# Second layer's attention weights and modulation rows made during the first layer's routed experts, and no elementwise work on GpSimd

## Chip, core and metric

One core of a Trainium2 chip runs the whole program in one launch. The metric is the device time of one execution in microseconds (us), as the median of several. The engines are TensorE (PE), VectorE (DVE), ScalarE (ACT), GpSimd (POOL) and SyncE (SP); SP, ACT and POOL also start DMAs, each on a queue of its own, in the order of their programs.

## What is computed

Two layers, each an attention and a feed-forward part behind an adaptive layer norm, on x of 4 sequences x 1024 tokens x 256, all in fp32. Each layer has six modulation rows per sequence, made from a condition c (4 x 256), and two of them are gates held away from zero:

```python
mod = (silu(c) @ wmod).reshape(4, 6, 1, 256)
sa, ca, ga, sb, cb, gb = (mod[:, i] for i in range(6))
ga = (2 * (ga >= 0) - 1) * maximum(abs(ga), 0.25)      # gb likewise
h = layernorm(x) * (1 + ca) + sa;  x = x + ga * attention(h)
h = layernorm(x) * (1 + cb) + sb;  x = x + gb * feed_forward(h)
```

The first layer's attention is a linear one with a memory, its feed-forward part two routed experts (1024 wide, top 1) and a shared one. The second layer's attention works in overlapping windows of 64 tokens with 16 heads; the attended rows are cut to the first 1024, so that only the first 544 tokens are projected. Its feed-forward part is 16 routed SwiGLU experts (top 2, capacity 640 rows each) and a shared SwiGLU expert, and its output is h + shared(h) + routed(h).

## The kernel before

Four stages follow one another, each a block in which the five engines run their own instruction streams and meet at semaphores.

1. **Layer 0** (to 345 us of the span): weights are split into a high and a low part (fp32r pairs), attention of chunk c+2, the norm of c+1 and the shared expert of c run interleaved in steps i = 0 to 7 of TensorE's loop. `out_b(c + 1)` (output projection, waits for ACT's a_combT) stands at i = 2 ahead of `up(c, 2)`. Tokens are scattered by expert into a DRAM table.
2. **Routed experts of layer 0** (345 to 548): 17 pairs of 128-token tiles, per pair 8 hidden steps h; per step ACT makes relu and the high part, VectorE the low part (ring `hidh2`, `hidl2` of six slots), and TensorE does up(n+1) and down(n-1). VectorE adds the bias, SP stores rows to `ffn_out`.
3. **layer1_attention** (548 to 870). SP loads `W_qkv`, `wmod` and seven small weights (L1338, L1340). POOL gathers the first layer's feed-forward rows of chunk c from `ffn_out` (`gather`, four indirect DMAs a chunk, L1363), and they are multiplied by the gate `gbrow0` and added to x (`ffn_add`): chunks 0 and 1 on VectorE (L1524, L1526), 2 to 7 on POOL (L1368, L1370). Eight chunks of 4 x 128 rows go through `turn(c)`: in turn c the engines do projections, scores, softmax and values of chunk c, the output of chunk c-1 and the second norm, modulation and router logits of chunk c-2, while ACT and VectorE also cut the window of chunk c+1 and, in the first turns, norm chunk c+2. The order within a turn is written out by hand per engine. Only five chunks need the first norm.
   - `rows(name, j)` (L150) makes a modulation row, spread over 128 partitions by 8 matmuls of 256 columns for each of two sequences' halves (16 in all): ga ahead of turn 0, gb, sb and cb in turn 0. VectorE's `gate` (three operations) makes ga and gb from two of them; with ga, `wog` (gated W_out) and `bog` (gated bias) are made ahead of turn 0.
   - POOL adds the gated bias `bog` to x (`bias`, L1388), and for chunk c-2 computes gb x h + x (`route`, L1394, L1396), which SP stores as `x_residual`; ACT's `keep` then copies h over x. POOL also does the power (-0.5) of every norm (L222).
   - ACT zero-fills the table of routed rows in DRAM by four DMAs of 2580 KB (`clear(i)`, L1485): one at the end of turns 0 and 1, two at the end of turn 2.
4. **shared_and_routing and experts** (870 to 1309): the shared expert runs in 8 units of 512 tokens, whose `mix` on VectorE multiplies by gb (L2230) and adds the stored stream (L2233); POOL scatters h by slot. Then the 16 experts.

A turn's end on ACT, as written before:

```python
if isinstance(c, int) and c < 3:
    clear(c)
    if c == 2:
        clear(3)
```

Of the kernel before, what the change touches and what calls it, by code (L numbers as in the profile page):

```python
# [10 lines left out]

# [13 lines left out]
P = 128  # L25
# [48 lines left out]
def build(nc, a, out):  # L74
    ctx = ExitStack()
    with ctx:
# [25 lines left out]

        layer0(nc, sb, sem, a, k, X, Y, dram)
# [3 lines left out]
        k["gbrow"] = sb("gbrow", [P, B, D])  # L107
# [7 lines left out]
        with ExitStack() as s:  # L115
            w = layer1_weights(nc, sb, s)
            layer1_attention(nc, sb, sem, a, k, w, X, Y, dram, shared)
        with ExitStack() as s:
            pre = expert_inputs(sb, sem, s)
            shared_and_routing(nc, sb, sem, a, k, X, Y, dram, shared, pre)  # L120
            experts(nc, sb, sem, a, k, X, Y, dram, pre)
# [127 lines left out]
def layer0(nc, sb, sem, a, k, X, Y, dram):  # L249


    with ExitStack() as s:  # L252
# [9 lines left out]
        wqkT, wvT = t("wqkT", [P, T2, P]), t("wvT", [P, T2, DM])  # L262
        wog, maug = t("wog", [P, 2, D]), t("maug", [P, DM + 1])
# [5 lines left out]
        cbrow, sbrow, gwd = t("cbrow0", [P, B, D]), t("sbrow0", [P, B, D]), t("gwdrow", [P, D])  # L269
# [5 lines left out]
        ex, sg = t("a_exp", [P, TOK]), t("a_sigma", [P, TOK])  # L275
        sq, sk = t("a_sq", [P, 2 * P]), t("a_sk", [P, 2 * P])
        vaug = t("a_v", [P, B, DM + 1])
        am = t("a_scores", [P, TOK + B * DM])
# [3 lines left out]
        memn, comb = t("a_mem", [P, B, DM]), t("a_comb", [P, B, DM])  # L282
        cT = t("a_combT", [P, 2 * P])


        hB = t("b_h", [P, B, D])
        tmp = t("f_gated", [P, B, D])
        stag = t("staging", [P, 2, 4 * D])
# [40 lines left out]
        hidl2 = work[:, 3 * TOK:6 * TOK].rearrange("p (i n) -> p i n", i=6)  # L329
        y2 = tmp[:].rearrange("p (q k) d -> p q k d", q=2)  # L330
# [49 lines left out]
        tables_in = sem("tables_in", s)  # L380
        rows_in = [sem(f"p2_rows{i}", s) for i in range(2)]
# [21 lines left out]
        def _(sp):  # L403
# [13 lines left out]
            sp.wait_ge(low_w, NW)  # L417
            sp.wait_ge(at, AT(NC - 1, "state"))
            sp.dma_start(b2rows[:, 0:2], a["L0_ffn_b2"].rearrange("e d -> (e d)").partition_broadcast(P).rearrange("p (e d) -> p e d", e=2)).then_inc(tables_in, 16)
# [42 lines left out]
            sp.wait_ge(stored[1], 16 * (NPAIR // 2))  # L462

# [63 lines left out]
        def _(act):  # L527
# [140 lines left out]
            def hidden2(i, h):  # L668
                n = HT0 * i + h
                act.wait_ge(pt_up, n + 1)  # L670
                if h == 0:
                    act.wait_ge(pv_b, i + 1)
                reach(act, pv_lo, n - 3)
                act.activation(hid2[:, n % 4], Y[:, n % 3, 0:W2], ACT.Relu, bias=b1of[:, i % 2, h:h + 1]).then_inc(pa_h, 1)  # L674
                reach(act, pt_down, n - 5)
                act.wait_ge(pa_h, PH(n, "relu"))
                act.copy(hidh2[:, n % 6], hid2[:, n % 4]).then_inc(pa_h, 1)  # L677
            in_high(0)
            for i in range(NPAIR):
                for h in range(HT0):  # L680
                    hidden2(i, h)
                    if h == 4 and i + 1 < NPAIR:
                        in_high(i + 1)

        @block.vector
        def _(v):
# [259 lines left out]
            def low2(i, h):  # L946
                n = HT0 * i + h
                v.wait_ge(pa_h, PH(n, "hi"))
                v.tensor_tensor(hidl2[:, n % 6], hid2[:, n % 4], hidh2[:, n % 6].bitcast(F32), ALU.subtract).then_inc(pv_lo, 1)  # L949

            def out(i, e):
# [3 lines left out]
                v.tensor_tensor(y2[:, i % 2], o, krow[:, bass.ds(e, 1), :].to_broadcast([P, 2, D]), ALU.add).then_inc(pv_y, 1)  # L955
            in_low(0)
# [4 lines left out]
            for i in range(NPAIR):  # L961
                for h in range(HT0):
                    low2(i, h)
                    if h == 1 and i:
# [11 lines left out]
        def _(pe):  # L976
# [150 lines left out]
            for c in TURNS:  # L1127
                for i in range(HT0):
# [6 lines left out]
                    if i == 2 and isB(c + 1):  # L1135
                        out_b(c + 1)
# [12 lines left out]
                    if isF(c):  # L1149
                        up(c, i)  # L1150
                        if i >= 2:
# [43 lines left out]
            def down2(i, h, e):  # L1195
# [8 lines left out]
                for k_ in range(2):  # L1204
                    ok, tk = o[:, k_ * D:(k_ + 1) * D], slice(k_ * P, (k_ + 1) * P)
                    pe.matmul(ok, hidh2[:, n % 6, tk], of(0), start=h == 0 and k_ == 0, stop=False)
                    pe.matmul(ok, hidh2[:, n % 6, tk], of(1), start=False, stop=False)
                    ins = pe.matmul(ok, hidl2[:, n % 6, tk], of(0), start=False, stop=h == HT0 - 1 and k_ == 1)
                ins.then_inc(pt_down, 1)

            rows_in_(0)
# [4 lines left out]
            for i in range(NPAIR):  # L1216
                e = n0 <= ORDER[i] * W2
                for h in range(HT0):
# [5 lines left out]
                    if h == 2 and i + 1 < NPAIR:  # L1224
                        rows_in_(i + 1)
                last = e
# [5 lines left out]
def layer1_weights(nc, sb, s):  # L1232
    w = {}
    w["qkvh"], w["qkvl"] = sb("qkvh", [P, T2, 3 * D], F32R, s), sb("qkvl", [P, T2, 3 * D], F32R, s)
    w["bqk"] = sb("bqk", [P, 2 * D], F32, s)
    w["bv"] = sb("bv", [P, T2], F32, s)
    w["wog"] = sb("wog1", [P, B, T2, D], F32, s)
    w["bog"] = sb("bog1", [P, B, D], F32, s)
    w["cb"], w["sb"] = sb("cbrow", [P, B, D], F32, s), sb("sbrow", [P, B, D], F32, s)
    w["rw"], w["rb"] = sb("rw", [P, T2, E1], F32, s), sb("rb", [P, E1], F32, s)  # L1240
    w["hm"] = sb("headmask", [P, 8], F32, s)
    w["par"] = sb("parity", [P, 2], F32, s)
# [3 lines left out]
def layer1_attention(nc, sb, sem, a, k, w, X, Y, dram, shared):  # L1246
# [4 lines left out]
    with ExitStack() as s:  # L1251
# [17 lines left out]
        h, xp = t("c_h", [P, B, D]), t("c_x", [P, B, D])  # L1269
# [4 lines left out]
        sv, sp_, sa, st = (sem(n, s) for n in ("scores_vec", "scores_pool", "scores_act", "scores_pe"))  # L1274
# [7 lines left out]
        wm = t("wm1", [P, T2, 4 * D])  # L1282
        qkv, wout, bout = t("qkv_raw", [P, T2, 3 * D]), t("wout_raw", [P, T2, D]), t("bout_raw", [P, D])
        sign, garow = z[:].rearrange("p b t n -> p (b t n)"), t("garow1", [P, B, D])
        G, gbrow0, slots = shared["rows"], k["gbrow0"], k["slots"]
        g_in = [sem(f"ffn_rows_in{q}", s) for q in range(2)]
        g_v, g_p = sem("ffn_added_vec", s), sem("ffn_added_pool", s)
        GA = Steps("gated x")
        loads, loads2 = sem("loads1", s), sem("loads1_more", s)
        wa, wv, wt = (sem(n, s) for n in ("weights1_act", "weights1_vec", "weights1_pe"))  # L1290
        WV = Steps("lo hm par0 par1 gahalf gaabs ga wog bog gbhalf gbabs gb")
        WA, WT_ = Steps("hi sb cb"), Steps("ga gb sb cb")
        seen_v, seen_p = (sem(f"win_seen_{e}", s) for e in ("vec", "pool"))
        NV, NP, NA, NT_ = Steps(LN_VEC), Steps(LN_POOL), Steps("h"), Steps("xT")
        SV, SP = Steps("win0 win1 qk"), Steps("bias")
# [4 lines left out]
        FP = Steps(LN_POOL + ["gate", "x"])  # L1300
# [5 lines left out]
        def norm_due(c):  # L1306

            return isinstance(c, int) and c + 2 < HC

        def pipeline(eng, turn):  # L1310
# [5 lines left out]
            with eng.Fori(3, NC - 1) as c:  # L1316
# [6 lines left out]
        def _(sp):  # L1323
            first = (
                (qkv[:], a["L1_attn_W_qkv"].rearrange("(t p) n -> p t n", p=P)),
                (wm[:], a["L1_wmod"].rearrange("(t p) n -> p t n", p=P)[:, :, 2 * D:6 * D]),
            )
            then = (
                (w["bqk"][:], a["L1_attn_b_qkv"][0:2 * D].partition_broadcast(P)),
                (w["bv"][:, 0:1], a["L1_attn_b_qkv"][2 * D:2 * D + P].rearrange("(p o) -> p o", o=1)),  # L1330
                (w["bv"][:, 1:2], a["L1_attn_b_qkv"][2 * D + P:3 * D].rearrange("(p o) -> p o", o=1)),
                (wout[:], a["L1_attn_W_out"].rearrange("(t p) n -> p t n", p=P)),
                (bout[:], a["L1_attn_b_out"].partition_broadcast(P)),
# [1189 lines left out]
```

## Time and profile before

| | us |
|---|---|
| median of 3 runs | 1313.01 (1310.95 to 1315.63) |
| profiled execution | 1310.51 |
| its span, first to last instruction | 1308.8 |
| routed experts of layer 0, in the span | 345 to 548 |
| layer1_attention | 548 to 870 |
| shared expert and routing, then experts | 870 to 1309 |

The mean granted TensorE clock is 0.924 of full speed. Rows of the profile name an engine, a line of the code, an operation, the tiles as out<-in, and a count; an idle time in brackets is put down to what released the engine. "issue" is idle time in which the engine waited for nothing that the profile shows. ACTq, SPq and POOLq rows are work of the sequencers, DMA issues among it, and are not counted as busy.

### The profile page before, as it was taken

To read this page: it belongs to the slowest core of one execution; us is meant where nothing else is said; L and a number is where in the kernel's file an instruction comes from. 1 tells how busy PE (TensorE), PEld (TensorE's weight loads), DVE (VectorE), ACT (ScalarE), POOL (GpSimd) and SP (SyncE) were. 2 spreads that over 40 slices of the span, in tenths; PEclk is the share of its full clock that TensorE was granted. 3 is DMA by queue.
4 is the path that set the end of the run, shared out by engine and by line. 5 is a ranking of instruction groups with operands and counts; after the bars stand their busy time and mean duration, and the time that the engine had idled before them with its cause. 6 is when DMAs were issued, how large, how long until landed. Compare 5 with 4: busy or idle time off the path is not lost. (4 is left out here: it accounts for less than half of the span.)

```text
span 1308.8 us, 21988 instructions
## 1 busy us (share of the span) xinstructions
PE 1126.3 (86%) x7590; PEld 1027.0 (78%) x7590; DVE 793.3 (61%) x1749; ACT 632.8 (48%) x1203; POOL 501.7 (38%) x382
## 2 busy tenths in 40 slices
PE   3889999999999999636678888748997999999995
PEld 3668888889899999625566777636886999999995
DVE  2478777776344343266677888656554666666662
ACT  3456666644566666422534334323443555555552
POOL 1321112212000000166652323212765488888886
PEclk9879999999999999858888888659997999999998
DMA  8111110000667766320999400043554567777753
GB/s 277 33 33 49 39 43 17 13 28 23 201 215 237 232 215 207 134 86 29 128 116 132 63 16 17 33 140 106 186 187 146 139 153 168 171 175 158 171 94 41
DMA packets 143299, 152.13 MB, mean 116 GB/s; under 512 B 13631, under 2 KB 134175, under 8 KB 143219
## 3 DMA queue, kind: packets, MB, share of 16 engines
q1 hardware_dynamic: 99458, 105.80, 25.4%
q0 software_dynamic: 21600, 34.04, 12.4%
q10 hardware_dynamic: 22160, 11.25, 7.8%
q8 instruction: 47, 0.77, 0.2%
q14 instruction: 34, 0.27, 0.1%
HBM read 68.45 MB, written 46.81 MB: 88 GB/s over the span
## 5 line engine op out<-in xcount | busy, mean ns | idle before, releaser
L2332 POOL DMA_INDIRECT out<-expert_out,ew_idx x80 | 141.3, 1766 | 34.6 <-issue 20.4
L244 PE MATMUL Y<-f_hS,sw 128*128 128x256 f32 (+1 forms) x400 | 133.7, 334 | 0.4 <-DMA sw<-rw 0.4
L949 DVE TENSOR_TENSOR f_parts<-f_hid,f_parts 128x256 fp32r<-128x256 f32 x136 | 57.8, 425 | 118.5 <-ACT f_parts L677 118.5
L245 PE MATMUL Y<-f_hS,sw 128*128 128x256 f32 (+1 forms) x400 | 127.2, 318 | 0.0
L246 PE MATMUL Y<-f_hS,sw 128*128 128x256 f32 (+1 forms) x400 | 126.7, 317 | 0.0
L244 PE MATMUL X<-expert_hin,ew_h 128*128 128x320 f32 (+1 forms) x384 | 120.1, 313 | 2.4 <-DVE expert_hin L1935 1.7
L245 PE MATMUL X<-expert_hin,ew_h 128*128 128x320 f32 (+1 forms) x384 | 119.1, 310 | 0.0
L246 PE MATMUL X<-expert_hin,ew_l 128*128 128x320 f32 (+1 forms) x384 | 118.9, 310 | 0.0
L2341 POOL DMA_INDIRECT ew_gains<-batch_gates,ew_batch x80 | 88.9, 1111 | 42.0 <-issue 22.6
L674 ACT ACTIVATE f_hid<-Y,b1of 128x256 f32<-128x256 f32 x136 | 64.5, 474 | 65.2 <-PE Y L246 25.8
L481 POOL DMA_INDIRECT ffn_rows<-b_h,slots x32 | 33.5, 1047 | 152.7 <-DVE slots L819 145.4
L2083 POOL DMA_INDIRECT expert_rows<-x,slot x64 | 66.4, 1037 | 56.2 <-DVE x L2193 36.1
L1373 POOL MEMSET zeros<- 128x129 f32 x1 | 0.2, 207 | 221.4 <-POOLq L252 221.4
L244 PEld LDWEIGHTS Y<-f_hS,sw 128*128 128x128 f32 x400 | 76.1, 190 | 7.3 <-issue 4.0
L246 PEld LDWEIGHTS Y<-f_hS,sw 128*128 128x128 f32 x400 | 75.3, 188 | 5.7
L245 PEld LDWEIGHTS Y<-f_hS,sw 128*128 128x128 f32 x400 | 75.6, 189 | 4.3 <-issue 1.4
L1918 ACT CAST expert_acth<-expert_act 128x640 fp32r<-128x640 f32 (+1 forms) x48 | 34.9, 728 | 86.8 <-DVE expert_act L1942 86.8
L244 PE MATMUL Y<-ew_dh,expert_acth 128*128 128x256 f32 (+1 forms) x240 | 70.5, 294 | 2.6 <-issue 2.6
L1095 PE MATMUL Y<-sw,f_parts 128*128 128x256 f32 x256 | 72.6, 284 | 0.0
L830 DVE TENSOR_TENSOR f_parts<-f_hid,f_parts 128x512 fp32r<-128x512 f32 x64 | 44.0, 687 | 47.2 <-ACT f_parts L587 46.7
L1096 PE MATMUL Y<-sw,f_parts 128*128 128x256 f32 x256 | 72.3, 282 | 0.0
L1097 PE MATMUL Y<-sw,f_parts 128*128 128x256 f32 x256 | 72.2, 282 | 0.0
(406 smaller groups left out, 3590.1 us busy)
## 6 DMA issues: line engine op xcount, KB each, us to landing
sw<-rw SPq DMA_DIRECT2D x68, 512.0 KB, 5.0
expert_rows<-zeros ACTq DMA_DIRECT2D x4, 2580.0 KB, 26.6
ew_rows<-expert_rows SPq DMA_DIRECT2D x16, 645.0 KB, 4.5
ew_raw<-in_L_ffn_w_gate SPq DMA_DIRECT2D x16, 352.0 KB
ew_raw<-in_L_ffn_w_up SPq DMA_DIRECT2D x16, 352.0 KB
a_xn<-ffn_rows SPq DMA_DIRECT2D x17, 256.0 KB, 4.6
ffn_out<-f_gated SPq DMA_DIRECT2D x17, 256.0 KB, 4.4
staging<-in_L_ffn_w SPq DMA_DIRECT2D x8, 512.0 KB, 3.7
```

What stands on the lines that cost most here:

```text
L244: pe.matmul(out, wh, xh, start=start, stop=False)
L245: pe.matmul(out, wh, xl, start=False, stop=False)
L246: return pe.matmul(out, wl, xh, start=False, stop=stop)
L674: act.activation(hid2[:, n % 4], Y[:, n % 3, 0:W2], ACT.Relu, bias=b1of[:, i % 2, h:h + 1]).then_inc(pa_h, 1)
L830: v.tensor_tensor(hidl[:, step(c, i) % 3], hid[:, i % 2], hidh[:, step(c, i) % 3].bitcast(F32), ALU.subtract).then_inc(low, 1)
L949: v.tensor_tensor(hidl2[:, n % 6], hid2[:, n % 4], hidh2[:, n % 6].bitcast(F32), ALU.subtract).then_inc(pv_lo, 1)
L1095: pe.matmul(o, hidh[:, q, bs[b]], w2[:, i, 0], start=i == 0 and b % 2 == 0, stop=False)
L1096: pe.matmul(o, hidh[:, q, bs[b]], w2[:, i, 1], start=False, stop=False)
L1097: ins = pe.matmul(o, hidl[:, q, bs[b]], w2[:, i, 0], start=False, stop=i == HT0 - 1 and b % 2 == 1)
L2083: pool.indirect_dma_start(dram["rows"], bass.IndirectOffsetOnAxis(slot[:, kk, tt:tt + 1], 0), tiles[:, tt, :], None, bounds_check=SLOTS - ...
L2332: pool.indirect_dma_start(dram["out"], bass.IndirectOffsetOnAxis(idx[:, un.q, j:j + 1], 0), sw.out[:, un.q, j, :], None, compute_op=ALU.ad ...
L2341: pool.indirect_dma_start(gains[:, un.q, j, :], None, dram["gates"], bass.IndirectOffsetOnAxis(batch[:, un.q, j:j + 1], 0), bounds_check=B ...
```

## The change

The second layer's raw weights and rows get a room that is allocated ahead of layer 0 (`layer1_room`); layer 0 lends parts of it for its own tiles, and later stages borrow it once the attention is done.

- SP loads the second layer's weights in layer 0, in four places behind waits. In the routed experts, pairs 1 to 4 make the rows sb, cb, gb and ga (`rows1`): 2 fp32 matmuls give the four sequences' rows on 4 partitions, ACT and VectorE split them, and 8 selector matmuls (K = 4) spread them over 128 partitions. ACT copies sb and cb, VectorE makes the gates, `wog`, `bog` and the head masks in pairs 3 to 7. The ring of the hidden parts goes from six slots to five.
- In layer 0's main loop `out_b(c + 1)` goes behind `up(c, 2)`.
- layer1_attention loses its loads, row matmuls and gates. It begins with the splits of `bog` and `W_qkv` and one norm; `norm(c + 1)` is made in turn c.
- `bog` is added by four matmuls (a one-row selector against its two parts) ahead of those of `out`. All `ffn_add` are on VectorE: chunk 1 ahead of turn 0, chunk 2 at the end of turn 0, 3 and 4 after turn 1, 5 and 6 after turn 2, 7 after turn 3. POOL keeps gathers and powers; in turn c it does the power of norm c+1, then that of chunk c-2, then waits for the adds and gathers.
- SP stores x itself; h times gb goes to the shared stage, where `mix` adds h ahead of the product with gb (one more VectorE operation per unit).
- All four `clear` come at the end of turn 3, which is unrolled with turns 0 to 2.

The diff, cut to its core:

```diff
@@ layer 0, SP
             sp.wait_ge(low_w, NW)
+            sp.dma_start(wmr, a["L1_wmod"].rearrange("(t p) n -> p t n", p=P)[:, :, 2 * D:6 * D]).then_inc(mod_in, 16)
...
+            sp.wait_ge(bt, BT(NC - 1, "out"))
+            sp.dma_start(w["qkv"][:], a["L1_attn_W_qkv"].rearrange("(t p) n -> p t n", p=P)).then_inc(qkv_in, 16)
+            sp.wait_ge(bv, BV(NC - 1, "gate"))
+            sp.dma_start(bout[:], a["L1_attn_b_out"].partition_broadcast(P)).then_inc(small1_in, 16)
             sp.wait_ge(sent, 16 * NT)
@@ layer 0, TensorE, main loop
-                    if i == 2 and isB(c + 1):
+                    if i == 2 and isB(c + 1) and not isF(c):
                         out_b(c + 1)
...
                         up(c, i)
+                        if i == 2 and isB(c + 1):
+                            out_b(c + 1)
@@ routed experts, ACT and VectorE
-                reach(act, pt_down, n - 5)
+                reach(act, pt_down, n - 4)
...
+                if i in (1, 2) and h == 7:
+                    act.wait_ge(rows1_pe, R1P(0, name))
...
+                if i == 3 and h in (6, 7):
+                    gate1(h - 6, "gb", gb1, flatB)
+                if i == 4 and h == 0:
+                    gate1(2, "gb", gb1, flatB)
@@ routed experts, TensorE
+            def rows1(i, h):
+                if not 1 <= i <= 4:
+                    return
+                j = (None, 1, 2, 3, 0)[i]
+                if h == 0:
+                    if i == 1:
+                        pe.wait_ge(mod_in, 16)
+                    elif i < 4:
+                        pe.wait_ge(rows1_act, R1A(0, "sb" if i == 2 else "cb"))
+                    else:
+                        pe.wait_ge(rows1_vec, R1V(0, "gbabs"))
+                    for t_ in range(T2):
+                        ins = pe.matmul(X[0:B, 0, 0:D], scb[:, 1, :, t_], wmr[:, t_, j * D:(j + 1) * D], start=t_ == 0, stop=t_ == T2 - 1)
+                    ins.then_inc(mod4, 1)
+                if h == 5:
+                    pe.wait_ge(rows1_vec, R1V(0, (None, "sblo", "cblo", "gblo", "galo")[i]))
+                    for b in range(B):
+                        for r4, first in ((r4h, True), (r4l, False)):
+                            ins = pe.matmul(X[:, b // 2, (b % 2) * D:(b % 2 + 1) * D], sel4[0:B, b:b + 1].to_broadcast([B, P]),
+                                            r4, start=first, stop=not first)
+                    ins.then_inc(rows1_pe, 1)
@@ layer1_attention, SP
+            def store(c):
+                sp.wait_ge(ov, OV(c, "x"))
+                reach(sp, stored, 16 * c)
+                sp.dma_start(dram["xres"].rearrange("(b c p) d -> p b c d", b=B, p=P)[:, :, c, :], x[:, :, c, 0:D]).then_inc(stored, 16)
@@ layer1_attention, POOL
             def turn(c, a, b, d, more):
-                if norm_due(c):
-                    norm(c + 2)
...
-                if a:
-                    bias(c)
+                if norm_due(c) and c:
+                    norm(c + 1)
+                if d:
+                    norm_pool(pool, lnf, fp, k["mhalf"], fv, FV(c - 2, "eps"))
                 if isinstance(c, int) and c <= 2:
-                    for j in ((3, 4), (5, 6), (7,))[c]:
-                        ffn_add(j)
-                        if j + 2 < NC:
-                            gather(j + 2)
-                if d:
-                    route(c - 2)
+                    for j in ((2,), (3, 4), (5,))[c]:
+                        pool.wait_ge(g_v, GA(j, "x"))
+                        gather(j + 2)
@@ layer1_attention, ACT
             def keep(c):
-                act.wait_ge(fp, FP(c, "x"))
+                act.wait_ge(fv, FV(c, "h"))
+                act.wait_ge(stored, 16 * (c + 1))
                 act.copy(x[:, :, c, 0:D], h[:]).then_inc(fa, 1)
...
-                if isinstance(c, int) and c < 3:
-                    clear(c)
-                    if c == 2:
-                        clear(3)
+                if isinstance(c, int) and c == 3:
+                    for i in range(4):
+                        clear(i)
@@ layer1_attention, VectorE
-                if isinstance(c, int) and c == 0:
-                    v.wait_ge(wa, WA(0, "cb"))
+                if isinstance(c, int) and c <= 3:
+                    for j in ((2,), (3, 4), (5, 6), (7,))[c]:
+                        ffn_add(j)
@@ layer1_attention, TensorE
             def out(c):
...
+                for r in range(2):
+                    for j, src in enumerate((bogh, bogl)):
+                        pe.matmul(Y[:, r], row0[:], src[:, r * 2 * D:(r + 1) * 2 * D], start=j == 0, stop=False)
                 pe.wait_ge(ov, OV(c, "z"))
@@ shared_and_routing, VectorE
                 v.wait_ge(sw.down_a, sw.DN(un.u, "tile3"))
+                v.tensor_tensor(o, o, tiles[:, bass.ds(4 * un.u, 4), 0:D], ALU.add).then_inc(mixed, 1)
+                v.wait_ge(mixed, MX(un.u, "added"))
                 v.tensor_tensor(o, o, k["gbrow"][:, bass.ds(un.pair, 1), :].to_broadcast([P, 4, D]), ALU.mult).then_inc(mixed, 1)
```

## Rows read from the trace of the kernel before

**Rows 1.** Table by stretches: length, busy PE, PEld, DVE, ACT, POOL (instructions), PEclk, DMA, GB/s.

```profile
345.00:548.00 203.00, 199.77 (x1687) 199.15 (x1685) 81.29 (x187) 126.86 (x288) 0.00 (x0) 1.00 0.65 209
...
746.00:774.00 28.00, 22.47 (x140) 19.32 (x139) 24.36 (x53) 11.81 (x22) 9.18 (x4) 0.87 0.05 19
...
908.00:990.00 82.00, 81.75 (x479) 69.10 (x478) 46.52 (x61) 35.06 (x71) 60.34 (x60) 1.00 0.57 188
```

**Rows 2.** Timeline of PE, attention block, six turn starts: start, us, engine, line, operation.

```profile
586.40 0.50 PE L244 MATMUL X<-qkvh,b_win 128*128 128x512 f32 x1 [2.02 <-DVE b_win L1547]
...
623.01 0.50 PE L244 MATMUL X<-qkvh,b_win 128*128 128x512 f32 x1 [1.78 <-DVE b_win L1547]
...
652.50 0.80 PE L244 MATMUL X<-qkvh,b_win 128*128 128x512 f32 x1 [3.84 <-DVE b_win L1547]
...
660.71 1.03 PE L229 MATMUL Y<-ident,xn 128*128 128x128 f32 x8
...
688.21 0.49 PE L244 MATMUL X<-qkvh,b_win 128*128 128x512 f32 x1 [2.31 <-DVE b_win L1547]
...
717.84 0.48 PE L244 MATMUL X<-qkvh,b_win 128*128 128x512 f32 x1
...
745.66 0.79 PE L244 MATMUL X<-qkvh,b_win 128*128 128x512 f32 x1 [3.33 <-DVE b_win L1547]
```

**Rows 3.** One line's instructions: the zero-fills' issues on ACT's queue, ns min/median/max.

```profile
L1485 ACTq DMA_DIRECT2D expert_rows<-zeros x4: 542/610/14937, 621.8 to 687.5; - x4
```

**Rows 4.** Timeline of ACT after the second of the adjacent fills.

```profile
703.04 2.12 ACT L1468 ACTIVATE b_zpairs<-Y,parity 128x1024 f32<-128x1024 f32 x2 [11.91 <-issue]
705.04 2.32 ACT L1442 COPY b_raw<-X 32x512 f32<-32x512 f32 x4
```

**Rows 5.** Timeline of PE, first layer's main loop and turn 0 of attention.

```profile
89.17 1.13 PE L1049 MATMUL X<-wog,a_combT 64*128 64x256 f32 x8 [1.97 <-ACT a_combT L562]
...
123.69 1.13 PE L1049 MATMUL X<-wog,a_combT 64*128 64x256 f32 x8 [1.04 <-ACT a_combT L562]
...
608.62 2.16 PE L1717 MATMUL X<-b_qk 64*128 64x128 f32 x32
...
617.62 3.62 PE L150 MATMUL Y<-wm,scb 128*128 128x256 f32 x16
```

**Rows 6.** Timelines of POOL, VectorE and ACT at the start of the attention block.

```profile
559.53 1.00 POOL L1363 DMA_INDIRECT gathered<-ffn_out,slots  x1 [0.30 <-issue]
...
560.95 1.23 DVE L1524 TENSOR_TENSOR gathered<-gathered,gbrow 128x1024 f32<-128x1024 f32 x1 [13.96 <-DMA gathered<-ffn_out,slots]
...
570.99 2.90 ACT L1422 ACTIVATE b_hT<-Y,mod 128x128 f32<-128x128 f32 x8 [26.23 <-PE Y L229]
```

**Rows 7.** One line's instructions: the gathers on POOL, ns min/median/max.

```profile
L1363 POOL DMA_INDIRECT gathered<-ffn_out,slots x32: 994/1014/2044, 550.3 to 643.7; - x32
...
DMA to landing us min/median/max: 2.7/3.2/13.8
```

**Rows 8.** Timeline of VectorE, turns 3 and 4 of attention.

```profile
710.15 0.33 DVE L1557 TENSOR_SCALAR b_scores<-b_raw,parity 128x256 f32<-128x256 f32 x1
...
715.43 1.29 DVE L1547 TENSOR_TENSOR b_win<-b_hT,b_win 128x512 fp32r<-128x512 f32 x2
...
720.82 1.40 DVE L186 BATCH_NORM_STATS2 ln1f_stats<-x 128x6 f32 x4 [0.80 <-DVE topi L1628]
...
726.27 2.28 DVE L1552 TENSOR_TENSOR b_qk<-X,bqk 128x2048 f32<-128x2048 f32 x1
...
735.20 2.45 DVE L1557 TENSOR_SCALAR b_scores<-b_raw,parity 128x256 f32<-128x256 f32 x1
```

**Rows 9.** DMA by queue: q10, the fills', over 621:650, 686:702.44 and 702.44:713.

```profile
q10 hardware_dynamic: 5136, 2.64, 80.7%
...
q10 hardware_dynamic: 3604, 1.86, 108.2%
...
q10 hardware_dynamic: 2541, 1.30, 126.8%
```

More of the change, by code:

```diff
@@ L1346, in _ @@
             sp.dma_start(shared["rawd"][0:F1 - 2 * P, 2], a["L1_ffn_sw_down"][2 * P:F1]).then_inc(shared["loads"], 16)
[L1348 to L1352 removed]
+            for c in range(3, NC):
                 store(c)
@@ L1489, in turn @@
                 if norm_due(c):
-                    norm(c + 2)
+                    norm(c + 1)
                 if b:
@@ L1630, in _ @@
             window(0)
-            v.reduce_sum(hm[:], ident[:].rearrange("p (h d) -> p h d", d=HD), AX.X).then_inc(wv, 1)
-            pairs = hm[:].rearrange("p (q r) -> p r q", r=2)
-            v.wait_ge(wv, WV(0, "hm"))
-            for i in range(2):
-                v.reduce_sum(par[:, i:i + 1], pairs[:, i], AX.X).then_inc(wv, 1)
-            v.wait_ge(wt, WT_(0, "ga"))
-            flat = lambda ap: ap.rearrange("p b d -> p (b d)")
-            gate(v, wv, WV, ("gahalf", "gaabs", "ga"), Y[:, 2:4].rearrange("p a n -> p (a n)"), flat(garow[:]), sign)
-            v.wait_ge(wv, WV(0, "ga"))
-            v.wait_ge(loads2, 16 * 7)
-            for g in range(T2):
-                ins = v.tensor_tensor(w["wog"][:, :, g, :], garow[:], wout[:, g:g + 1, :].to_broadcast([P, B, D]), ALU.mult)
-            ins.then_inc(wv, 1)
-            v.tensor_tensor(w["bog"][:], garow[:], bout[:].unsqueeze(1).to_broadcast([P, B, D]), ALU.mult).then_inc(wv, 1)
+            ffn_add(1)
             def turn(c, a, b, d, more):
-                first = isinstance(c, int) and c == 0
-                if first:
-                    projections(c)
                 if norm_due(c):
-                    norm(c + 2)
+                    norm(c + 1)
                 if d:
@@ L1654, in turn @@
                     normed(c - 2)
-                if a and not first:
+                if a:
                     projections(c)
@@ L1773, in turn @@
                 if norm_due(c):
-                    if c == 2:
-                        pe.wait_ge(ov, OV(0, "x"))
-                    norm(c + 2)
-                first = isinstance(c, int) and c == 0
-                if first:
-                    rows("gb", 3)
+                    if c >= 2:
+                        pe.wait_ge(ov, OV(c - 2, "x"))
+                    norm(c + 1)
                 if b:
@@ L1783, in turn @@
                     scores(c)
-                if first:
-                    rows("sb", 1)
                 if d:
@@ L1789, in turn @@
                     values(c)
-                if first:
-                    rows("cb", 2)
                 if b:
```

324 lines of the change are left out of this document (177 added, 147 removed).

## Prediction

> **What bounds the kernel now.** I read the table by stretches first. In the routed experts of the first layer TensorE is busy 199.77 of 203 us, and in the shared experts 81.75 of 82; in a late turn of the second layer's attention no engine is (PE 22.47, DVE 24.36, ACT 11.81 of 28) [rows 1]. So work put into the first two costs its TensorE time, work of other engines there costs nothing, and the attention block, where nearly everything of the change happens, is a chain. Its beats are the first projections of each turn, P0 to P5 at 586.40, 623.01, 652.50, 688.21, 717.84 and 745.66 [rows 2]: turns 0 to 4 take 36.6, 29.5, 35.7, 29.6 and 27.8 us. The chain of a full turn runs through VectorE's queue in a written order: norm of a coming chunk, statistics of c-2, eviction of q and k, modulation, transposes of c-1, softmax, window c+1.
>
> Last I read ACT's four zero-fills, whose cost decides the sign. Three of their issues took about 0.6 us; the one that came straight behind another took 14.94, from 687.5 [rows 3], and the next work on ACT starts at 703.04 with 11.91 us of idle put down to issue [rows 4]. That one wait was nearly free: turn 3, in which it fell, took 29.6.
>
> **Layer 0.** out_b moved behind up(c,2): TensorE waited 1.97 for a_combT once and 1.04 three times with the same pattern (one of the three is shown) [rows 5]. Taking these away gives -5.1; nothing new is late, as the up matmuls are ready.
>
> **Rows made in the routed experts.** Each of four rows is 2 fp32 matmuls and 8 by the selector. Sixteen of the old kind took 3.62, so 0.226 each [rows 5]; the stretch's 1687 matmuls of mostly 256 columns took 0.118 each [rows 1]. 4 x (0.45 + 0.94) = 5.6. Pair 4 waits for a gate step of VectorE queued at the end of pair 3: I add 1.0, and 0.3 for the hand-offs: +6.9 (5.6 to 10). The copies, gates, wog and bog are hidden: VectorE is busy 81.29 and ACT 126.86 of 203 there [rows 1]. Uncovered they would be some 20 operations of about 1.2. The loads stand on SP's queue ahead of its wait for the scattered rows, and each waits for a step that the scattering needs too, so the routed experts' loads start no later: 0 (to +2, three late issues of 0.6 as in [rows 3]).
>
> **Start of attention.** Before, the first add waited 13.96 for its gather, which landed beside the weight loads [rows 6]. Those loads are gone. POOL starts at 550.3, four gathers at about 1.0 plus 0.3 between them, and the median landing is 3.2 [rows 6, 7]: 558.4 instead of 560.95. (The split of bog and qkv on ACT and VectorE, about 4 us, lies under that wait; without the cover it would be paid whole.) From the start of that add to the end of b_hT at 570.99 + 2.90 took 12.95 [rows 6]; a window of 2.1 follows (its VectorE half 1.29, [rows 8]). P0 is then 573.5, against 586.40: -12.9 (-9 to -15).
>
> **Turn 0** loses the row matmuls, the gates and norm(2) ahead of the softmax. P0 + 8.2 for projections after an idle PE (652.50 to 660.71) [rows 2], 10.8 after the 2.28 eviction [rows 8], 13.1 after 2.16 of scores [rows 5], 15.5 after pairs of 2.32 [rows 4], and 6.57 from the first softmax step to the end of window(1) (710.15 to 715.43 + 1.29) [rows 8]: 22.2 against 36.6: -14.4 (-11 to -16).
>
> **Turns 1 to 3.** VectorE takes the feed-forward adds (2.5 a chunk by [rows 6]), and POOL must start gathers before the next norm's power; a set of four is 5.3 us, 5.5 with one lengthened [rows 7]. Turn 1: the power waits for gather(4), 3.4 late, which the removed bias adds pay back: 0. Turn 2: the first add ends about 3.6 after the beat (1.1 for the end of the turn before, then 2.5), and gathers 5 and 6 hold POOL until 14.6. From the power on VectorE has about 2.3 to finish xn (of the 5.5 of a whole norm, 720.82 to 726.27), 14.4 for statistics to transposes (720.82 to 735.20) and 6.57 for softmax and window [rows 8], with some 1.5 of hand-offs: 24.8. Turn 2 takes 39.4, +3.8. Turn 3 has two adds and gather(7) ahead of its power, at about 11.0: 35.8, +6.2. Together +10 (0 to +18): the lower end if POOL frees early.
>
> **Turn 4, the zero-fills.** The four, spread over turns 0 to 2 before, now come together on ACT's queue behind turn 3's diagonal. A fill is 5136 packets; 3604 of the two (10272) had gone when the second issue came back, so 6668 were outstanding; 2541 then went in 10.56 us, 240 per us [rows 9]. A third issue would come back 5136 packets later, 21.4 us, and the fourth another 21.4. From the first issue on: 0.6 + 14.9 + 21.4 + 21.4 = 58.3. The first should come where the first of the pair came before, 1.3 ahead of the beat (687.5 less 0.6 against P3): ACT is held until P4 + 57.0. Its next instruction is split(3), and behind that stand pairs(4), routed(2), the exponential and window(5); for these wait VectorE's transposes and softmax, and PE's values, out and logits. Before, ACT came back at 687.5 + 14.94 = 702.44, and the next beat was P4 at 717.84, 15.4 later. With 0.9 for the bias that is P5 at P4 + 73.3, where the turn took 27.8: +45 (+43 to +48).
>
> ACT's keep now also waits for a store of x; the stores share the DMA engines with the fills until 4 x 21.4 = 86 after the first issue, which is early in turn 5 and before that turn's keep: 0. The hold could be less or nothing if the issue was late for another reason than the backlog: rivals A and B. Of this the Trainium skill says, in "Perfetto Trace Analysis", section "DMA Instruction — HWDGE (DVE, Sync)", that the issuing sequencer is held until the descriptors have been generated, and that these go into a buffer that fills: the trace agrees with 0.6 and 14.94.
>
> **Turns 5 to 7 and the end.** Beside POOL's adds the first softmax step took 2.45 at 735.20, where 0.33 does at 710.15, and from that step to the beat it was 10.5 (745.66) against 6.6 to the window's end [rows 2, 8]: up to 3.7 gained a turn. Four bias matmuls (0.9, 0.23 each as the old row matmuls) and PE's own sequence take a part: -2.8 in each of turns 5 and 6, -1.5 for the rest: -7.1 (0 to -11). The stores of x without POOL's product end nothing: the stage ends on PE and VectorE.
>
> **Shared experts.** One more 128x1024 operation (the residual's add) a unit, 1.23 [rows 6], on VectorE, 46.52 of 82 busy while TensorE is full [rows 1]: hidden in all units but the last, whose pieces are exposed: +1.5 (0 to +4).
>
> **Sum**: -5.1 + 6.9 - 12.9 - 14.4 + 0 + 10 + 45 - 7.1 + 1.5 = +23.9. The profiled execution took 1310.5 us, span 1308.8; with the sum it gives 1334.4. The median shown is 1313.0, 2.5 more, which gives 1336.9; I say 1336.
>
> **Rivals.** (A) The fills don't hold ACT: issues of 0.6 each, or returns that come sooner since nothing else is on the queue. For it: three of four issues were short [rows 3]. Against it: nothing but the fills was moving while the long one lasted [rows 9]. Turn 4 is then some 28: +23.9 - 45 = -21, 1292, faster; it decides from a held time under 33 us, where turn 4 takes less than 49 and the sum turns negative. The Trainium skill states, in "DMA: Bandwidth & Descriptors", section "Issuing engines are not separate DMA queues", that starting a DMA usually takes the sequencer little beside the transfer; by that rule this rival would be the outcome. The 14.94 here speaks against it. (B) Half a hold: the queue's depth counts something other than packets and lets one more fill in. ACT is held for 0.6 + 14.9 + 0.6 + 21.4 = 37.5, turn 4 takes 52.5 and the sum is +3.4: 1313 to 1317, no change that can be told. (C) The hold as forecast, and POOL worse: VectorE's adds lengthen the gathers (the longest took 2.04 against 1.01 [rows 7]); eight of these and a stall at pair 4 of 3 instead of 1 give 10 more: 1347. (D) The change doesn't do what it says at the start: a gather still lands late (13.8 was the longest [rows 7]), which puts the first add near 569 and P0 near 584: 1347.
>
> **How the numbers follow.** The forecast has 0.58, and its own range by the bounds above, most of which lie on either side of it independently, is 1322 to 1348; C and D together 0.14, A 0.19, B 0.09. A range of 1290 to 1349 leaves out the lower half of A and the upper half of C and D, somewhat under 2 in 10. About 0.3%, 4 us, is what a measurement of this kernel can tell from none. Faster: A and the low edge of B, 0.2; same: most of B, 0.07; slower: the forecast, C and D, 0.73.
>
> **What the changed profile must show.** Right: four adjacent zero-fill issues at the end of turn 3 of about 0.6, 15, 21 and 21 us; ACT's split after them with some 46 us of idle put down to issue; turn 4 over 70; the first projections about 13 earlier counted from the block's start, and the second ones 22 after them; POOL's power waiting behind gathers in turns 2 and 3; the softmax steps of 0.33 and 0.5 in every turn; some 7 us more of PE in the routed experts. Wrong: short third and fourth issues; a turn 0 over 26; or waits for a_combT that come back elsewhere in layer 0.

## The result and the profile after

The changed kernel takes 1350.46 us (median of 4 runs, 1349.29 to 1350.94), the kernel before 1312.16 in the same series: ratio 1.0286, 95% interval 1.0264 to 1.0308. It is slower, as forecast, by 38 us instead of 24, and 1.5 us outside the range.

The profiled execution has a span of 1349.2 against 1308.8: +40.4. The first projections of the turns, on TensorE's timeline of the kernel after, answer to [rows 2]:

```profile
582.32 0.77 PE L245 MATMUL X<-qkvh,b_win 128*128 128x512 f32 x1 [5.12 <-DVE b_win L1626]
...
605.31 0.80 PE L245 MATMUL X<-qkvh,b_win 128*128 128x512 f32 x1 [3.30 <-DVE b_win L1626]
...
639.04 0.58 PE L245 MATMUL X<-qkvh,b_win 128*128 128x512 f32 x1
...
681.27 0.48 PE L245 MATMUL X<-qkvh,b_win 128*128 128x512 f32 x1
...
718.65 0.48 PE L245 MATMUL X<-qkvh,b_win 128*128 128x512 f32 x1
...
788.71 0.48 PE L245 MATMUL X<-qkvh,b_win 128*128 128x512 f32 x1
...
815.14 0.48 PE L245 MATMUL X<-qkvh,b_win 128*128 128x512 f32 x1
```

Turns 0 to 5 take 23.0, 33.7, 42.2, 37.4, 70.1 and 26.4 us. Turn 4 alone is longer by more than the whole loss. ACT's timeline shows why; a row with ACTq is an issue on its sequencer, and it answers to [rows 3] and [rows 4]:

```profile
715.43 0.66 ACTq L1573 DMA_DIRECT2D expert_rows<-zeros  x1
...
716.12 16.74 ACTq L1573 DMA_DIRECT2D expert_rows<-zeros  x1
...
732.88 40.36 ACTq L1573 DMA_DIRECT2D expert_rows<-zeros  x2
773.55 2.12 ACT L1556 ACTIVATE b_zpairs<-Y,layer_room 128x1024 f32<-128x1024 f32 x2 [53.98 <-issue]
```

The four zero-fills' issues last 0.66, 16.7 and twice about 20: from the first to the return of the last 57.8 us, where 58.3 had been worked out. split(3) then starts 54.9 us into turn 4, and the next beat is 15.2 behind it.

At the start of the block, the timelines of POOL, VectorE and ACT answer to [rows 6]: from the first gather to P0 it is 22.5 us instead of 36.05, and the add waits 3.94 for its gather instead of 13.96.

```profile
559.82 1.06 POOL L1480 DMA_INDIRECT gathered<-ffn_out,slots  x1 [0.58 <-issue]
```
```profile
567.19 1.23 DVE L1605 TENSOR_TENSOR gathered<-gathered,gbrow 128x1024 f32<-128x1024 f32 x1 [3.94 <-DMA gathered<-ffn_out,slots]
```
```profile
577.24 2.90 ACT L1510 ACTIVATE b_hT<-Y,mod 128x128 f32<-128x128 f32 x8 [15.57 <-PE Y L230]
```

The other two places that grew are not in attention. Two stretches of TensorE's timeline in pair 1 of the routed experts, and SP's loads for pairs 1 and 2:

```profile
363.86 1.18 PE L1323 MATMUL X<-f_parts,select 4*128 4x256 f32 x8
364.96 0.38 PE L245 MATMUL Y<-f_hS,sw 128*128 128x256 f32 x1
...
369.43 1.03 PE L1317 MATMUL X<-layer_room,scb 128*4 128x256 f32 x4
370.39 0.39 PE L245 MATMUL Y<-f_hS,sw 128*128 128x256 f32 x1
```
```profile
353.25 3.83 SPq L476 DMA_DIRECT2D sw<-rw  x4
...
367.53 3.81 SPq L476 DMA_DIRECT2D sw<-rw  x4
```

The two fp32 matmuls of a row stand in the trace as four, 0.96 us from the first to what follows. With 1.10 for the eight by the selector and some 0.1 at each of the four changes of kind, a pair with a row takes 14.3 us. Before, the same two loads of SP were 11.8 apart:

```profile
355.46 4.02 SPq L449 DMA_DIRECT2D sw<-rw  x4
...
367.26 3.83 SPq L449 DMA_DIRECT2D sw<-rw  x4
```

In a unit of the shared expert, VectorE's timeline has the added operation (L2278), and the waits of TensorE in 946 to 1028 (us in total, times, longest) say who is late, where TensorE was full before [rows 1]:

```profile
968.18 1.22 DVE L2278 TENSOR_TENSOR shared_sums<-shared_sums,x 128x1024 f32<-128x1024 f32 x1 [2.46 <-ACT shared_sums L1974]
969.54 1.22 DVE L2280 TENSOR_TENSOR shared_sums<-shared_sums,gbrow 128x1024 f32<-128x1024 f32 x1
970.80 1.23 DVE L2283 TENSOR_TENSOR shared_sums<-shared_sums,sw_stream 128x1024 f32<-128x1024 f32 x1
971.95 0.68 DVE L1990 TENSOR_TENSOR shared_act<-X,shared_silu 128x512 f32<-128x512 f32 x1
```
```profile
PE X L245 <- DVE shared_hin L1983: 2.0, 5, 0.4
PE X L245 <- DVE shared_act L1990: 2.0, 5, 0.4
```

The product for the next SwiGLU step (L1990) stands behind the three operations in VectorE's queue. The half of a unit that holds them went from 6.0 to 7.37 us. Before, the product followed two operations with no gap, so there was no room for a third:

```profile
933.31 1.23 DVE L2230 TENSOR_TENSOR shared_sums<-shared_sums,gbrow 128x1024 f32<-128x1024 f32 x1 [2.47 <-ACT shared_sums L1926]
934.57 1.23 DVE L2233 TENSOR_TENSOR shared_sums<-shared_sums,sw_stream 128x1024 f32<-128x1024 f32 x1
935.71 0.68 DVE L1942 TENSOR_TENSOR shared_act<-X,shared_silu 128x512 f32<-128x512 f32 x1
```

### The profile page after: what moved, and what is told of

It reads as the page before. It is cut to its first block and busy times, and to the rows that moved or that the text cites. A ratio compares the mean times of both kernels' runs of the same rounds, so it can differ in the third digit from the quotient of the medians.

```text
span 1349.2 us, 21907 instructions
## 1 busy us (share of the span) xinstructions
PE 1134.6 (84%) x7606; PEld 1030.6 (76%) x7606; DVE 794.0 (59%) x1777; ACT 634.0 (47%) x1210; POOL 412.8 (31%) x346
## 5 line engine op out<-in xcount | busy, mean ns | idle before, releaser
L2385 POOL DMA_INDIRECT out<-layer_room,ew_idx x80 | 139.9, 1749 | 36.2 <-issue 20.1
L997 DVE TENSOR_TENSOR f_parts<-f_hid,f_parts 128x256 fp32r<-128x256 f32 x136 | 57.8, 425 | 119.3 <-ACT f_parts L706 119.0
L2394 POOL DMA_INDIRECT layer_room<-batch_gates,ew_batch x80 | 90.0, 1125 | 50.1 <-DVE ew_weight L2463 26.3
L510 POOL DMA_INDIRECT ffn_rows<-layer_room,slots x32 | 33.5, 1046 | 149.5 <-DVE slots L867 142.2
L1966 ACT CAST expert_acth<-expert_act 128x640 fp32r<-128x640 f32 (+1 forms) x48 | 34.9, 727 | 87.4 <-DVE expert_act L1990 87.4
L245 PEld LDWEIGHTS X<-expert_hin,ew_h 128*128 128x128 f32 (+1 forms) x384 | 69.4, 181 | 3.4 <-issue 3.1
```

The source lines that it names most:

```text
L245: pe.matmul(out, wh, xh, start=start, stop=False)
L997: v.tensor_tensor(hidl2[:, n % 5], hid2[:, n % 4], hidh2[:, n % 5].bitcast(F32), ALU.subtract).then_inc(pv_lo, 1)
L1966: act.copy(self.acth[0:m, un.q, f, :], self.act[0:m, f, :]).then_inc(self.main_a, 1)
L2385: pool.indirect_dma_start(dram["out"], bass.IndirectOffsetOnAxis(idx[:, un.q, j:j + 1], 0), sw.out[:, un.q, j, :], None, compute_op=ALU.ad ...
L2394: pool.indirect_dma_start(gains[:, un.q, j, :], None, dram["gates"], bass.IndirectOffsetOnAxis(batch[:, un.q, j:j + 1], 0), bounds_check=B ...
```

## The experiments

Each is an edit of the changed kernel, if nothing else is said. The times of before in the same series were 1314.05 for the first four, 1312.09 for the next four and 1311.96 for the last.

**The zero-fills spread again**, at the end of turns 0, 1 and 2 as before.

```diff
-                if isinstance(c, int) and c == 3:
-                    for i in range(4):
-                        clear(i)
+                if isinstance(c, int) and c < 3:
+                    clear(c)
+                    if c == 2:
+                        clear(3)
```

> The changed kernel with its four zero-fills put back to where they stood: one at the end of turns 0 and 1, two at the end of turn 2. Theory (ACT's sequencer is held by each issue until the backlog of the queue has shrunk): the hold of 58 us is replaced by one wait of about 15 us in turn 3, where ACT has nothing else to do for 12 of them. Turn 4 goes from 70.1 to about 27, turn 3 gains 1 to 2: 1350.5 - 42 = about 1309. Rival (the fills cost what they move, by taking the DMA engines from gathers and stores, wherever they stand): turn 4 shrinks but turns 1 to 3 grow by most of it: above 1330.

1310.12 us, ratio 0.9969 (0.9953 to 0.9986). Turn 4 takes 28.1; turns 1, 2 and 3 take 34.9, 42.7 and 37.7, together 1.8 more. The hold of 58 us is gone: the one issue that still stands right behind another lasts 19.3 in turn 3, and that turn is only 0.3 longer. The fills' bytes cost little.

**The kernel before with all four fills at the end of turn 2**, which is that one part of the change alone.

```diff
-                if isinstance(c, int) and c < 3:
-                    clear(c)
-                    if c == 2:
-                        clear(3)
+                if isinstance(c, int) and c == 2:
+                    for i in range(4):
+                        clear(i)
```

> The kernel before with one part of the change alone: its four zero-fills all at the end of turn 2. Theory (held sequencer): the issues take 0.6, about 15, 21 and 21 us, ACT comes back 57 us into turn 3 and that turn grows from 29.6 to about 72: 1312 + 43 = 1355. Rival (turn 4 of the changed kernel is long for another of its edits, such as the store that keep waits for, or the bias matmuls): no more than the turn's slack is used, 1312 to 1325.

1353.29 us, ratio 1.0301 (1.0274 to 1.0328). ACT's timeline:

```profile
691.91 0.65 ACTq L1485 DMA_DIRECT2D expert_rows<-zeros  x1
...
692.60 13.33 ACTq L1485 DMA_DIRECT2D expert_rows<-zeros  x1
...
705.96 40.62 ACTq L1485 DMA_DIRECT2D expert_rows<-zeros  x2
747.18 2.12 ACT L1468 ACTIVATE b_zpairs<-Y,parity 128x1024 f32<-128x1024 f32 x2 [51.05 <-issue]
```

The hold is 54.7, and turn 3 grows from 29.6 to 67.2, +37.5: less than the 42 expected, as the hold is a little shorter. The rest of the +42.4 in span is mostly turn 1, 33.4 instead of 29.5, which has no fill any more; what differs there is TensorE's clock (last section).

**The gathers behind the powers of the next turn.**

```diff
-                if isinstance(c, int) and c <= 2:
-                    for j in ((2,), (3, 4), (5,))[c]:
+                if isinstance(c, int) and 1 <= c <= 3:
+                    for j in ((2,), (3, 4), (5,))[c - 1]:
```

> The changed kernel with POOL's gathers moved behind the two powers of the following turn. Theory (turns 1 to 3 are long because the power of the coming norm waits behind gathers, and PE's transposes of that norm stand ahead of everything else in the turn): the powers come 3.5 earlier in turn 1, 6.5 in turn 2, 1 in turn 3, and the turns shrink by as much: 1350.5 - 11 = about 1339.5. Rival (VectorE's own feed-forward adds, 2.5 a chunk, are what is late): less than 3, about 1348 to 1350.

1334.15 us, ratio 1.0154 (1.0131 to 1.0178). Turns 1 to 3 take 25.9, 35.5 and 36.2: -7.8, -6.8 and -1.2. The second and third are as expected; the first gains more than twice what the power does. POOL's and TensorE's timelines of turn 1, first of the changed kernel, then of this one:

```profile
612.33 1.00 POOL L1480 DMA_INDIRECT gathered<-ffn_out,slots  x1 [0.30 <-issue]
613.34 1.05 POOL L223 TENSOR_TENSOR ln1a_y<-ln1a_vareps,mhalf 128x4 f32<-128x4 f32 x1
```
```profile
616.66 1.09 PE L230 MATMUL Y<-ident,xn 128*128 128x128 f32 x8 [2.81 <-DVE xn L216]
617.59 6.51 PE L1792 MATMUL Y<-b_vT,b_attdiag 128*128 128x64 f32 x32
```
```profile
610.05 1.04 POOL L223 TENSOR_TENSOR ln1a_y<-ln1a_vareps,mhalf 128x4 f32<-128x4 f32 x1 [16.98 <-DVE ln1a_vareps L194]
```
```profile
614.00 1.03 PE L230 MATMUL Y<-ident,xn 128*128 128x128 f32 x8
614.87 3.68 PE L1792 MATMUL Y<-b_vT,b_attdiag 128*128 128x64 f32 x32
```

The power comes 8.0 and 4.5 behind the beat. In the changed kernel TensorE waits 2.81 for xn, and the 32 matmuls behind the transposes take 6.51 instead of 3.68. The stretches with them by the table (the third number from the end is the granted clock) have 0.56 and 1.00 of full speed, that is near the lower of its levels, 1.2 GHz, and at the higher, 2.4 GHz:

```profile
616.66:628.00 11.34, 11.31 (x72) 10.90 (x72) 3.86 (x2) 5.01 (x10) 0.00 (x0) 0.56 0.01 1
```
```profile
614.00:626.00 12.00, 9.57 (x86) 8.76 (x85) 7.45 (x6) 7.29 (x14) 1.96 (x2) 1.00 0.11 33
```

**One column of the added operation.**

```diff
-                v.tensor_tensor(o, o, tiles[:, bass.ds(4 * un.u, 4), 0:D], ALU.add).then_inc(mixed, 1)
+                v.tensor_tensor(o[:, :, 0:1], o[:, :, 0:1], tiles[:, bass.ds(4 * un.u, 4), 0:1], ALU.add).then_inc(mixed, 1)
```

> The changed kernel with the added VectorE operation of the shared expert's units cut to one column of 256 (it leaves out the residual h in the other columns, in all units but the last). Theory (1.23 us more on VectorE between two products of the SwiGLU is not hidden, although VectorE is busy only 47 of 82 us: the half-units that hold it went from 6.0 to 7.37): they go back to 6.0 to 6.1, six or so of them: 1350.5 - 7 = about 1343.5. Rival (the stage is longer for another reason, such as scatters or the borrowed room): half-units stay at 7.4, 1350.

1344.46 us, ratio 1.0232 (1.0207 to 1.0257). The half-units take 6.32 instead of 7.37: some 1.0 of the 1.36 is the operation, the rest the instruction that is left (0.31 to the next).

**The fills on SP in the first layer** (shown is what SP gains; the zeros are made at the start of the first layer, and ACT's four issues go).

```diff
+            sp.wait_ge(k["zero_in"], 1)
+            for i in range(4):
+                sp.dma_start(dram["rows"][i * SLOTS // 4:(i + 1) * SLOTS // 4].rearrange("(p q) (i r) -> p (q i) r", p=P, i=2),
+                             k["zeros"][:].unsqueeze(1).to_broadcast([P, SLOTS // 2 // P, ROW // 2])).then_inc(k["zero_out"], 16)
             sp.wait_ge(at, AT(NC - 1, "state"))
```

> The changed kernel with its four zero-fills issued by SP in the first layer, between the loads at 217 us and SP's next wait, which ended at 284: SP has 67 us of nothing there, and the hold is 58. Theory: attention loses the hold, turn 4 takes 27 to 28 instead of 70.1, turn 3 loses nothing, the first layer is as long as before: 1350.5 - 43 = about 1307. Rival: the fills' 86 us of writing delay the loads behind them on SP's queue, or the scattered rows, so that the first layer or its routed experts start later by 5 to 20: 1312 to 1327.

1308.82 us, ratio 0.9958 (0.9941 to 0.9976). SP is held for 61.1 us from 216.69, and that costs at most 0.5 us: its next load waits until 283.74 anyway, then 13.8 for the queue, and pair 1's weights are loaded at 353.78 instead of 353.25. Turn 4 takes 28.1.

**Three mends together**: these fills, the gathers behind the powers, and the residual added in pieces.

```diff
-                v.wait_ge(sw.down_a, sw.DN(un.u, "tile3"))
-                v.tensor_tensor(o, o, tiles[:, bass.ds(4 * un.u, 4), 0:D], ALU.add).then_inc(mixed, 1)
...
+                for j, n, last in ((0, 2, "tile1"), (2, 1, "tile2"), (3, 1, "tile3")):
+                    v.wait_ge(sw.down_a, sw.DN(un.u, last))
+                    v.tensor_tensor(o[:, j:j + n], o[:, j:j + n], tiles[:, bass.ds(4 * un.u + j, n), 0:D], ALU.add).then_inc(mixed, 1)
+                    v.wait_ge(mixed, MX(un.u, f"added{j}"))
+                    v.tensor_tensor(o[:, j:j + n], o[:, j:j + n], k["gbrow"][:, bass.ds(un.pair, 1), :].to_broadcast([P, n, D]), ALU.mult).then_inc(mixed, 1)
```

> Three mends at once: the zero-fills on SP in the first layer, POOL's gathers behind the powers of the following turn, and in the shared expert's units the residual added and gated in pieces as ACT's tiles land, in the 2.5 us that VectorE waited for the last tile. Theory: the gains add, -43, -17 and -6: 1350.5 - 66 = about 1284, half-units of 6.0 to 6.3. Rival: VectorE is still late in the half-units (more instructions, a wait at each), which then stay over 7, and the time is about 1291.

1284.36 us, ratio 0.9776 (0.9751 to 0.9801): the gains add. The half-units are back at 6.0. On VectorE's timeline the first piece begins 0.26 after its queue came to it, where the whole waited 2.46, and L1987, the product, now waits for TensorE:

```profile
906.17 0.69 DVE L2276 TENSOR_TENSOR shared_sums<-shared_sums,x 128x512 f32<-128x512 f32 x1 [0.26 <-ACT shared_sums L1971]
...
909.32 1.23 DVE L2281 TENSOR_TENSOR shared_sums<-shared_sums,sw_stream 128x1024 f32<-128x1024 f32 x1
910.75 0.69 DVE L1987 TENSOR_TENSOR shared_act<-X,shared_silu 128x512 f32<-128x512 f32 x1 [0.20 <-PE X L248]
```

**The selector matmuls of one sequence.**

```diff
-                    for b in range(B):
+                    for b in range(1):
```

> The changed kernel with the selector matmuls of one sequence instead of four (it leaves out the rows of the other three): 2 of 8 in each of pairs 1 to 4. Those pairs take 14.3 us where the others take 11.8. Theory (PE's own matmuls make the difference: 4 of the mod row, as each fp32 one is two, and 8 by the selector): 6 times 0.12 to 0.14 less a pair, 13.5; all four 3.0 to 3.4 us earlier. Rival (waits for the hand-offs between PE, ACT and VectorE make it): 14.1 or more a pair.

One run, 1346.62 us. A pair with a row takes 13.62 (SP's loads at 353.24 and 366.86), 0.67 less for 6 matmuls: 0.11 each, close to the 0.118 of the sum. So the selectors had been priced about rightly; what was missing lies in the fp32 matmuls and the changes of kind.

**out_b put back.**

```diff
-                    if i == 2 and isB(c + 1) and not isF(c):
+                    if i == 2 and isB(c + 1):
                         out_b(c + 1)
...
-                        if i == 2 and isB(c + 1):
-                            out_b(c + 1)
```

> The changed kernel with out_b(c + 1) put back ahead of up(c, 2). The move gained 2.2 us by the start of the routed experts, not 5.1. Theory (five new waits of the router's matmuls for VectorE's h, 2.7 us in all, gave the rest back): put back, PE waits for a_combT 5.1 us more and those five waits are gone, so the routed experts begin 2.2 to 2.5 later. Rival (the move does nothing, and the 2.2 come from the tiles that were placed elsewhere): the routed experts begin within 0.5 of the changed kernel's.

One run, 1355.28 us. TensorE's waits in 36 to 345, of the changed kernel and of this one:

```profile
PE X L1140 <- ACT layer_room L591: 3.3, 2, 3.1
PE X L1147 <- DVE layer_room L828: 2.7, 5, 1.3
```
```profile
PE X L1140 <- ACT layer_room L591: 8.1, 5, 3.1
...
PE X L1147 <- DVE layer_room L828: 0.7, 1, 0.7
```

As the theory has it, the move takes 4.8 off the one wait and puts 2.0 on another. But POOL's first gather comes 4.0 later than in the changed kernel (563.78 against 559.82), not 2.2: beside these waits the move is worth another 1.2 that no row names, and other edits of the first layer must then cost about 1.8 (4.0 less the 2.2 that was seen). That was not followed further.

**The feed-forward adds in VectorE's gaps**, on top of the three mends: chunks 2 and 3 behind turn 0's eviction, 4 and 5 behind turn 1's, 6 and 7 at the end of turn 2; POOL's gathers follow.

```diff
                 if a:
                     projections(c)
+                if isinstance(c, int) and c <= 1:
+                    for j in ((2, 3), (4, 5))[c]:
+                        ffn_add(j)
...
-                if isinstance(c, int) and c <= 3:
-                    for j in ((2,), (3, 4), (5, 6), (7,))[c]:
+                if isinstance(c, int) and c == 2:
+                    for j in (6, 7):
                         ffn_add(j)
```

> The kernel with the three mends, and VectorE's feed-forward adds moved: chunks 2 and 3 behind the eviction of turn 0, 4 and 5 behind that of turn 1, where VectorE waits 5 and 7.5 us for ACT, and 6 and 7 left at the end of turn 2; POOL's gathers follow them. Theory (at the end of a turn each add costs its full 2.5 us, since VectorE's queue is the chain there): turn 1 loses 2.5, turn 2 loses 5, turn 3 is as before, turn 4 loses 1 to 2.5: 1284.4 - 9 = about 1275. Rival (turns 2 and 3 are bound elsewhere, or the moved adds fill the gap and delay the softmax): 1281 to 1287.

1273.58 us, ratio 0.9714 (0.9673 to 0.9755): the fastest, 77 us under the changed kernel and 38 under the kernel before. Turns 1 to 4 take 25.2, 29.3, 35.7 and 23.7 instead of 25.8, 35.4, 36.2 and 28.1. Turn 2 lost 6.1 where 5 was expected and turn 4 lost 4.4; turn 1 lost only 0.6, and turn 5 gave back 1.4 (26.0 for 24.6).

## Why the prediction missed

The mechanism that decides the sign was right in its place and its size. The sum was too small because several steps were sized too low. Term by term, from the two traces (us):

| step | predicted | measured | from |
|---|---|---|---|
| layer 0 | -5.1 | -2.2 | SP's loads for pair 1, 355.46 to 353.25 |
| rows in the routed experts | +6.9 | +11.7 | the rest of POOL's first gather, 550.35 to 559.82 |
| start to P0 | -12.9 | -13.6 | first gather to P0, 36.05 to 22.50 |
| turn 0 | -14.4 | -13.6 | beats |
| turns 1, 2, 3 | 0, +3.8, +6.2 | +4.2, +6.5, +7.7 | beats |
| turn 4 | +45 | +42.2 | beats |
| turns 5, 6 | -5.6 | -4.3 | beats |
| from P7 to the stage's end | -1.5 | -6.8 | 802.32 to 869.73; 841.04 to 901.62 |
| shared experts | +1.5 | +7.2 | to the experts' first matmul, 1004.06 and 1043.15 |
| experts | 0 | +1.3 | to the end |
| sum | +23.9 | +40.4 | |

**Zero-fills: right.** Held 57.8 for 58.3; both rivals against the hold fell, and the hold was shown alone in the kernel before and taken away in two ways. The +42.2 is just under its range of +43 to +48, since the first issue came 3.2 ahead of the beat and not 1.3. That an issue returns with the backlog and not after a time, the packets show: in five runs on ACT's queue the second issue came back after 13.3 to 19.3 us, each time with 3600 to 3940 packets gone, and the third and fourth of the changed kernel came back 5525 and 5366 packets later, where 5136 had been assumed. All fills have one size, so packets can't be told from bytes here. It is the sequencer that is held and not the transfer that is slow: on SP in the first layer the same four issues held for 61 us and cost at most 0.5. The Trainium skill's sentence that starting a DMA usually takes the sequencer little beside the transfer ("DMA: Bandwidth & Descriptors", section "Issuing engines are not separate DMA queues") holds here for a first fill, 0.66, and not for those behind it, 13.3 to 21.6. What the Trainium skill has in "Perfetto Trace Analysis", section "DMA Instruction — HWDGE (DVE, Sync)", a sequencer held until the descriptors of its DMA have been generated, into a buffer that may not hold them all, agrees with these.

**"4 x (0.45 + 0.94) = 5.6"** failed in the first factor. [rows 5] was read as the price of a matmul of the program; L150 stands there as 16 where the program has 8 for a row (4 sequences, 2 halves of the sum; the 16 named ahead of the prediction are the trace's), since each fp32 one is two in the trace. Two of them are four: 0.96 and not 0.45. Some 0.4 of changes between the kinds was left out too. That is 2.48 a pair instead of 1.39; the wait at pair 4 was priced at 1.0 and is some 0.6. The other 1.1 is in two later pairs, 12.5 and 12.2 us instead of 11.8, so what was taken as hidden there was not quite; by what, was not tested.

**"Hidden in all units but the last"** failed. It rested on VectorE's mean share of 46.52 in 82 us. What decides is the order of the queue at one place: between ACT's last tile and the next product VectorE had room for the two operations of before, not for three. The experiment that cuts the operation gives most of it back, and pieces in the idle 2.46 ahead of it all of it.

**Turns 1 to 3** were right in kind: powers behind gathers, adds at their full price. Turn 1's "which the removed bias adds pay back: 0" failed, but not in the wait: TensorE waited 2.81 for xn where it had waited 2.58 before, so the late power was paid back. What the sum left out is TensorE's clock. The projections ahead of that wait took 8.5 us at a granted clock of 0.65, before 5.9 at 1.00; the transposes and values behind it 7.4, before 4.5; the rest of the turn was 1.5 shorter. With the gathers moved the wait is gone and the turn takes 25.9, so the lateness of 3.5, priced one for one, was worth 7.8. The upper bound of +18 for the three was just passed by the measured 18.5.

**Layer 0**: "nothing new is late" failed. The matmuls behind out_b in the chain wait for VectorE's h five times instead of once, 2.0 us more. By the one run without it the move is still worth 4.0 of the 5.1; the rest of what was missing, 1.8, lies in other edits of the first layer, and which stays open.

**The end of attention** was sized too low in gain: -6.8 for -1.5. The softmax was not it: its first two steps, which took 2.45 and 2.11 in turn 4 before and take 0.33 and 0.48 now, took 0.33 and 0.48 in turn 7 already before. Half of the 6.8 is in the last values, 5.99 us instead of 7.09, and the last output matmuls:

```profile
844.28 6.12 PE L1753 MATMUL Y<-wog,b_z 128*128 128x256 f32 x16 [2.56 <-DVE b_z L1589]
```
```profile
878.60 3.72 PE L1808 MATMUL Y<-layer_room,b_z 128*128 128x256 f32 x16 [0.87 <-DVE b_z L1668]
```

The granted clock from P7 to the stage's end is 0.80, before 0.70. Four bias matmuls now stand in the wait ahead of the outputs; whether they keep the clock up was not tested. The bound of -11 for turns 5 to 7 and the end was just reached. The size of turns 5 and 6 itself differs between runs with the clock: 26.4 and 25.9 at 0.87 and 0.93 in this profile, 24.65 and 24.62 at 1.00 in the run with one sequence's selectors, whose attention is the same.

**The early gain** (start and turn 0: -27.3 predicted, -27.2 measured) was right, so rival D fell; the longest landing of a gather is 3.4. Of rival C the lengthened gathers are hardly seen, the longest 1.58 at the start and 1.42 in the turns, and the stall at pair 4 is 0.6. That the 1347 of C and D is nearer to the measured time than the forecast's 1336 is chance.

The time is 1.5 us outside the range, so it would have lain inside with any one of the larger misses put right. The rows' pairs and the shared units, +11.7 for +6.9 (5.6 to 10) and +7.2 for +1.5 (0 to +4), both went beyond their own bounds; they are 10.5 of the 16.5 that were missing in the span, and for both a further row of the trace of before, read at the place itself, would have shown most of it.

## What to carry to other kernels

Issue large DMAs from a sequencer that has nothing else to do: with the fills here, 2580 KB each, a second one directly behind the first held its sequencer until some 70% of the first's packets had gone (13 to 19 us), and each further one for about a whole transfer (20 us). What an added operation costs is read at its place in the queue, from the idle time behind which it stands to the next instruction that another engine waits for, never from a mean share. Count an operation's instructions in the trace against those of the program before pricing it.

## What the runs showed of the hardware that was not expected

A short wait of TensorE can be followed by a lower clock that costs as much again. In turn 1 of the changed kernel it waited 2.81 us and then ran its 32 matmuls at 6.51; with the wait gone they took 3.68. So in all runs but one: in the seven with a wait there, of 2.58 to 4.08 us, they took 6.39 to 6.93, and in the three without one 3.68. The exception is the kernel before, which waited 2.58 and took 3.68; with its fills moved out of turn 0 the same wait was followed by 6.93:

```profile
631.46 1.09 PE L229 MATMUL Y<-ident,xn 128*128 128x128 f32 x8 [2.58 <-DVE xn L215]
632.39 3.68 PE L1742 MATMUL Y<-b_vT,b_attdiag 128*128 128x64 f32 x32
```
```profile
632.56 1.30 PE L229 MATMUL Y<-ident,xn 128*128 128x128 f32 x8 [2.58 <-DVE xn L215]
633.65 6.93 PE L1741 MATMUL Y<-b_vT,b_attdiag 128*128 128x64 f32 x32
```

The table of the first has a granted clock of 0.88 in the 12.5 us from there, that of the second 0.59, and turn 1 is 3.9 longer. So the length of the wait alone does not decide it; what in the turn before made the difference was not settled.
